# Layer 2 attention with products nobody reads between TensorE's own, and layer 3 feed-forward by halves

### What is the reference?

```python
def _L2_xattn_ref(x, cond, Wq, bq, Wkv, bkv, Wp, bp):      # 16 heads of 16
    q = (x @ Wq + bq).reshape(1, B * N, H, hd)
    kv = (cond @ Wkv + bkv).reshape(1, -1, 2, H, hd)
    q, k = _fq_sym(q * scale, axis=-1), _fq_sym(k, axis=-1)  # rounded to 8 bits
    v = _fq_sym(v, axis=2)
    attn = softmax(einsum('bhqd,bhkd->bhqk', q, k))
    attn = _fq_unsigned(attn, axis=-1)
    return einsum('bhqk,bhkd->bqhd', attn, v).reshape(B, N, C) @ Wp + bp

def _L3_ffn_ref(x, w_gate, w_up, w_down):                  # hidden width 1024
    # _mx_linear rounds both operands in blocks of 32 that share a power of two
    gate = _mx_linear(x, w_gate)
    up = _mx_linear(x, w_up)
    return _mx_linear(silu(gate) * up, w_down)
```

### Which lines change?

In layer 2's attention the bank that held the mixed values (128 of its 512 columns) gets a second part of 384 columns, `unread`. TensorE writes products of the identity and 384 columns of the keys there, three behind each piece of scores and two ahead of each mix, eleven a unit; behind the pieces they are left out in the round in which VectorE still has to read the bank (one unit in eight). The wait for that read is moved ahead of the mix's other wait. Nothing reads `unread`.

In layer 3's feed-forward the gate and up products, Silu and the product of both are made in halves of 512 columns, gate and up in turn. The rounding's last instruction, which multiplied by a constant and a broadcast scale in float32, becomes a product of two bf16 operands with the scale prepared by a new small instruction, and it is made in halves for the hidden values; transposes, copies and down products follow by halves, the last of the copies on VectorE between the two sums into X.

```diff
@@ -573,7 +573,7 @@
 
 MX_BLOCK = 32
 EXPONENT = 0x7F800000
-MX_LINKS = 7
+MX_LINKS = 8
 MX_W_ROUND, MX_W_LARGEST = ROUND * 2.0 ** -1, 6.0
 
 
@@ -594,8 +594,21 @@
 F8_LEAST = 2.0 ** -6
 
 
-def mx_round(nc, link, x, eighth, clipped, shared, out, largest):
-
+def mx_round(nc, link, x, eighth, clipped, shared, least, out, largest):
+
+
+    mx_scale(nc, link, x, eighth, clipped, shared, least, largest)
+    return mx_back(nc, clipped, least, out)
+
+
+def mx_back(nc, clipped, least, out):
+
+    split = lambda v: v.rearrange("p (b i) -> p b i", i=MX_BLOCK)
+    blocks = clipped.shape[1] // MX_BLOCK
+    return nc.vector.tensor_tensor(split(out), split(clipped), least[:, 0:blocks].unsqueeze(2).to_broadcast([P, blocks, MX_BLOCK]), ALU.mult)
+
+
+def mx_scale(nc, link, x, eighth, clipped, shared, least, largest):
 
     blocks = x.shape[1] // MX_BLOCK
     split = lambda v: v.rearrange("p (b i) -> p b i", i=MX_BLOCK)
@@ -606,9 +619,9 @@
     link(ts(low.bitcast(I32), low.bitcast(I32), EXPONENT, None, ALU.bitwise_and))
     link(ts(low, low, 0.25, 2.0 ** -126, ALU.mult, ALU.max))
     link(nc.vector.reciprocal(inv, low))
+    link(ts(least[:, 0:blocks], low, 1.0 / F8_LEAST, None, ALU.mult))
     link(stt(out=split(eighth), in0=split(x), scalar=F8_LEAST, in1=wide(inv), op0=ALU.mult, op1=ALU.mult, saturate=False))
     link(ts(clipped, eighth, largest * F8_LEAST, -largest * F8_LEAST, ALU.min, ALU.max))
-    return stt(out=split(out), in0=split(clipped), scalar=1.0 / F8_LEAST, in1=wide(low), op0=ALU.mult, op1=ALU.mult)
 
 
 
@@ -1931,6 +1944,7 @@
 
 
 L2_LAG = 2
+WARM_BETWEEN, WARM_MIX = 3, 2
 L2_TENSOR_ORDER = (("score", 1, 2), ("score", 2, 0), ("score", 2, 1), ("mix", -L2_LAG))
 L2_VECTOR_ORDER = (("find", 1, 2), ("largest", 1), ("move", 1), ("find", 2, 0), ("find", 2, 1), ("finish", -L2_LAG))
 L2_GROUP = 4
@@ -2071,7 +2085,9 @@
             r, rT = st.sb("r", [P, TURNS_OUT, T_KEYS], I16), st.sb("rT", [P, TURNS_OUT, NT_KEYS, P], I16)
             top, larger, shift = st.sb("top", [P, DEPTH, L2_PIECES]), st.sb("larger", [P, DEPTH]), st.sb("shift", [P, DEPTH])
             sums, total = st.sb("sums", [P, DEPTH, NT, L2_GROUP, L2_PIECES]), st.sb("total", [P, NT, L2_GROUP])
-            ps_s, ps_o = st.ps("ps_s", [P, L2_BANKS * L2_BANK]), st.ps("ps_o", [P, NT, L2_GROUP * HD])
+            ps_s, last_bank = st.ps("ps_s", [P, L2_BANKS * L2_BANK]), st.ps("last_bank", [P, L2_BANK])
+            ps_o = last_bank[:, 0:NT * L2_GROUP * HD].rearrange("p (n c) -> p n c", n=NT)
+            unread = last_bank[:, NT * L2_GROUP * HD:]
             names = ("s_made", "topped", "shift_made", "exp_made", "o_made", "summed", "out_made")
             s_made, topped, shift_made, exp_made, o_made, summed, out_made = (st.sem(s) for s in names)
             turned = [[st.sem(f"turned{p}{j}") for j in range(2)] for p in range(TURNS_OUT)]
@@ -2093,6 +2109,11 @@
 
                 @block.tensor
                 def _(pe):
+                    def keep_warm(count):
+
+                        for _ in range(count):
+                            nc.tensor.matmul(unread, env.identb[:], KT[:, 0, 0:unread.shape[1]], start=True, stop=True)
+
                     def score(m, k):
                         h, n = divmod(m, NT)
                         rows = slice(h % PAIR * BASE, (h % PAIR + 1) * BASE)
@@ -2103,15 +2124,19 @@
                             ins = nc.tensor.matmul(bank_of(bank, width)[:, c:c + L2_BANK], QT[rows, h // PAIR, n * P:(n + 1) * P],
                                                    KT[rows, h // PAIR, first + c:first + c + L2_BANK], start=True, stop=True)
                         ins.then_inc(s_made, 1)
+                        mixed = m - (1 if k == L2_PIECES - 1 else 2) - L2_LAG - 1
+                        if (mixed + 1) % (NT * L2_GROUP) > 0:
+                            keep_warm(WARM_BETWEEN)
 
                     def mix(m):
                         h, n = divmod(m, NT)
+                        group, of_group = divmod(h, L2_GROUP)
+                        if n == 0 and of_group == 0:
+
+                            pe.wait_ge(out_made, group)
+                        keep_warm(WARM_MIX)
                         for j in range(2):
                             pe.wait_ge(turned[m % TURNS_OUT][j], 16 * (m // TURNS_OUT + 1))
-                        group, of_group = divmod(h, L2_GROUP)
-                        if n == 0 and of_group == 0:
-
-                            pe.wait_ge(out_made, group)
                         for t in range(NT_KEYS):
                             ins = nc.tensor.matmul(ps_o[:, n, of_group * HD:(of_group + 1) * HD], rT[:, m % TURNS_OUT, t, :].bitcast(F16), V[:, t, h * HD:(h + 1) * HD], start=(t == 0), stop=(t == NT_KEYS - 1))
                         ins.then_inc(o_made, 1)
@@ -2548,12 +2573,13 @@
 
     H = a["L3_ffn_w_gate"].shape[0]
     HK = H // P
+    HALF, HKH = H // 2, HK // 2
     X, identb = env.X, env.identb
     upT, downT = env.l3f_up, env.l3f_down
     with Stage(nc, "l3f") as st:
         row_norm = RowNorm(st, "norm")
         xh, shared = st.sb("xh", [P, D]), st.sb("shared", [P, 2, H // MX_BLOCK])
-        eighth, clipped = st.sb("eighth", [P, H], F8), st.sb("clipped", [P, H], BF16)
+        eighth, clipped, least = st.sb("eighth", [P, H], F8), st.sb("clipped", [P, H], BF16), st.sb("least", [P, H // MX_BLOCK], BF16)
         xq = st.sb("xq", [P, DEPTH, D], BF16)
         xT = st.sb("xT", [P, DEPTH, KD, P], BF16)
         act_gate = st.sb("act_gate", [P, H])
@@ -2561,13 +2587,15 @@
         iq = st.sb("iq", [P, H], BF16)
         iT = st.sb("iT", [P, HK, P], BF16)
         ps_gate, ps_up = st.ps("ps_gate", [P, H]), st.ps("ps_up", [P, H])
-        ps_x = st.ps("ps_x", [P, KD, P], BF16)
-        ps_i = st.ps("ps_i", [P, HK, P], BF16)
+        ps_t = st.ps("ps_t", [P, 2, HK, P], BF16)
+        ps_x, ps_i = ps_t[:, :, 0:KD, :], ps_t[:, :, 0:HKH, :]
+        cols = lambda half: slice(half * HALF, (half + 1) * HALF)
+        blocks = lambda half: slice(half * HKH, (half + 1) * HKH)
         ps_y = st.ps("ps_y", [P, NT, 512])[:, :, 0:D]
         names = ("x_step", "i_step", "xq_made", "x_turned", "x_copied", "gate_made", "up_made", "silu_made", "inter_made", "iq_made",
-                 "i_turned", "i_copied", "y_made", "added")
+                 "i_turned", "i_copied", "last_copied", "y_made", "added")
         (x_step, i_step, xq_made, x_turned, x_copied, gate_made, up_made, silu_made, inter_made, iq_made,
-         i_turned, i_copied, y_made, added) = (st.sem(s) for s in names)
+         i_turned, i_copied, last_copied, y_made, added) = (st.sem(s) for s in names)
         X_LINKS = 1 + MX_LINKS - 1
         with st.block(clears=False) as block:
             @block.gpsimd
@@ -2581,21 +2609,24 @@
                 def round_x(n, p):
                     link = Steps(dve, x_step, n * X_LINKS)
                     link(row_norm.apply(nc, dve, xh[:], X, n))
-                    mx_round(nc, link, xh[:], eighth[:, 0:D], clipped[:, 0:D], shared, xq[:, p, :], 7.5).then_inc(xq_made, 1)
+                    mx_round(nc, link, xh[:], eighth[:, 0:D], clipped[:, 0:D], shared, least, xq[:, p, :], 7.5).then_inc(xq_made, 1)
                     assert link.count == X_LINKS
                     dve.wait_ge(xq_made, n + 1)
 
                 def round_inter(n):
-                    dve.wait_ge(silu_made, n + 1)
-                    dve.wait_ge(up_made, n + 1)
-                    nc.vector.tensor_tensor(inter[:], act_gate[:], ps_up[:], ALU.mult).then_inc(inter_made, 1)
-                    dve.wait_ge(inter_made, n + 1)
-                    if n > 0:
-                        dve.wait_ge(i_turned, n)
+                    for half in range(2):
+                        dve.wait_ge(silu_made, 2 * n + half + 1)
+                        dve.wait_ge(up_made, 2 * n + half + 1)
+                        nc.vector.tensor_tensor(inter[:, cols(half)], act_gate[:, cols(half)], ps_up[:, cols(half)], ALU.mult).then_inc(inter_made, 1)
+                    dve.wait_ge(inter_made, 2 * (n + 1))
                     link = Steps(dve, i_step, n * (MX_LINKS - 1))
-                    mx_round(nc, link, inter[:], eighth[:], clipped[:], shared, iq[:], 7.5).then_inc(iq_made, 1)
+                    mx_scale(nc, link, inter[:], eighth[:], clipped[:], shared, least, 7.5)
                     assert link.count == MX_LINKS - 1
-                    dve.wait_ge(iq_made, n + 1)
+                    for half in range(2):
+                        if n > 0:
+                            dve.wait_ge(i_turned, 2 * (n - 1) + half + 1)
+                        mx_back(nc, clipped[:, cols(half)], least[:, half * HALF // MX_BLOCK:], iq[:, cols(half)]).then_inc(iq_made, 1)
+                    dve.wait_ge(iq_made, 2 * (n + 1))
 
                 def add(n):
                     dve.wait_ge(y_made, n + 1)
@@ -2607,8 +2638,10 @@
 
                 for n in range(NT):
                     round_inter(n)
-                for n in range(NT):
-                    add(n)
```

(66 more changed lines are left out.)

### What did one profiled run look like?

The page is one execution under the profiler, slowest core; times in us unless marked ns, Lnnn a source line. Parts: engine busy times, 40 slices in busy tenths (PEclk is TensorE's granted clock), DMA queues, the critical chain, the costliest instruction groups (busy, mean ns, idle before and its releaser), DMA issues. The chain is left out here.

```text
span 657.2 us, 9763 instructions; the slowest of 8 cores (645.2 to 657.2 us)
## 1 busy us (share of the span) xinstructions
PE 528.5 (80%) x3196; PEld 372.3 (57%) x3196; DVE 469.3 (71%) x1172; ACT 384.1 (58%) x866; POOL 51.9 (8%) x80
## 2 busy tenths in 40 slices
PE   0799999977999988999996769867788774599743
PEld 0588888865587867788874358522222222166522
DVE  4588888875398887878854959358888882837465
ACT  6588888872426577754751232368898882425321
POOL 1122222210000000000002300100000000020000
PEclk9999999996999999999997889985555555759976
DMA  8502222301597433433614035109989993100000
GB/s 247 186 1 97 97 97 97 116 0 26 191 282 238 153 97 130 127 97 106 200 35 144 1 138 140 49 9 170 159 160 161 163 150 76 55 0 1 1 0 17
DMA packets 103074, 69.24 MB, mean 105 GB/s; under 512 B 72976, under 2 KB 98672, under 8 KB 101872
## 3 DMA queue, kind: packets, MB, share of 16 engines
q1 hardware_dynamic: 103024, 68.62, 39.9%
HBM read 51.57 MB, written 0.26 MB: 79 GB/s over the span
## 5 line engine op out<-in xcount | busy, mean ns | idle before, releaser
L2136 ACT ACTIVATE l2x_r<-l2x_ps_s,l2x_shift,l2x_q_scale 128x512 int16<-128x512 f32 (+1 forms) x96 | 87.5, 918 | 15.9 <-DVE l2x_shift L2167 14.9
L2151 DVE TENSOR_REDUCE l2x_top<-l2x_ps_s 128x1 f32<-128x512 f32 (+1 forms) x96 | 79.8, 863 | 14.3 <-PE l2x_ps_s L2103 13.7
L2103 PE MATMUL l2x_ps_s<-KT,l2x_QT 64*128 64x512 bf16 x128 | 66.8, 600 | 24.3 <-ACT l2x_r L2136 22.2
L343 PE MATMUL l0x_ps<-l0x_w_buf,KT 128*128 128x256 f32 (+1 forms) x256 | 51.4, 345 | 7.3 <-ACT KT L482 6.5
L1161 PE MATMUL l0f_ps_g<-HT,l0f_up 128*128 128x256 f32 (+1 forms) x188 | 49.7, 386 | 9.3 <-DVE l0f_hid L1205 6.6
L1173 PE MATMUL l0f_ps_y<-l0f_down,l0f_hid 128*128 128x256 f32 (+1 forms) x188 | 49.5, 386 | 1.5 <-DVE l0f_hid L1207 1.5
L1161 PE MATMUL l0f_ps_u<-HT,l0f_up 128*128 128x256 f32 (+1 forms) x188 | 48.2, 379 | 0.0
L343 PEld LDWEIGHTS l0x_ps<-l0x_w_buf,KT 128*128 128x128 f32 x256 | 40.8, 200 | 12.7 <-issue 5.7
L1202 DVE TENSOR_TENSOR l0f_hid<-l0f_hid,l0f_ps_u 128x256 f32<-128x256 f32 (+1 forms) x47 | 19.8, 420 | 36.3 <-ACT l0f_hid L1193 24.6
L1161 PEld LDWEIGHTS l0f_ps_g<-HT,l0f_up 128*128 128x128 f32 (+1 forms) x188 | 34.0, 189 | 19.1 <-issue 9.7
L2103 PEld LDWEIGHTS l2x_ps_s<-KT,l2x_QT 64*128 64x128 bf16 x128 | 10.3, 104 | 58.0 <-ACT l2x_r L2136 54.5
(11 more groups left out here) (463 smaller groups left out, 1179.5 us busy)
## 6 DMA issues: line engine op xcount, KB each, us to landing
l0f_up<-in_l0f_up SPq DMA_DIRECT2D x23, 512.0 KB, 4.3
l0x_w_buf<-in_l_w SPq DMA_DIRECT2D x8, 1024.0 KB, 6.5
l0f_down<-in_l0f_down SPq DMA_DIRECT2D x23, 256.0 KB, 4.5
l0x_p_buf<-in_l_p SPq DMA_DIRECT2D x8, 512.0 KB, 7.4
l3x_wo<-in_l3x_o SPq DMA_DIRECT2D x1, 2048.0 KB, 13.3
CT<-in_ctxT SPq DMA_DIRECT2D x1, 1792.0 KB, 20.7
l0f_stage<-in_L_ffn_w_gate SPq DMA_DIRECT2D x1, 1024.0 KB, 8.9
l1f_up<-in_l1f_upT SPq DMA_DIRECT2D x1, 1024.0 KB, 12.0
```

The costliest lines, as they stand in the source:

```text
L343: ins = mm(ps_ab[:, att, j:j + cnt, :], xs[:, LIN.index(lin), k, tile(m)], w[:, k, s0:s0 + cnt, :], start=(k == 0), stop=(k == KD - 1))
L2103: ins = nc.tensor.matmul(bank_of(bank, width)[:, c:c + L2_BANK], QT[rows, h // PAIR, n * P:(n + 1) * P], KT[rows, h // PAIR, first + c:fir ...
L2136: nc.scalar.activation(r[:, m % TURNS_OUT, first:first + width], bank_of(bank, width), ACT.Exp, scale=q_scale[:, n, h:h + 1], bias=shift[: ...
L2151: nc.vector.tensor_reduce(top[:, m % DEPTH, k:k + 1], bank_of(bank, width), AX.X, ALU.max).then_inc(topped, 1)
```

### What were the times without the change?

| | |
|---|---|
| time, median of 3 runs | 658.96 us (658.15 to 659.45) |
| the profiled execution | 659.16 us; span 657.2 us on its slowest core |
| spans of the eight cores | 645.2 to 657.2 us |
| mean granted clock of TensorE, by core | 0.842 to 0.863 |
| busy: PE, DVE, ACT | 528.5, 469.3, 384.1 us |
| three successive shifts of layer 2's attention start at (L2167) | 501.51, 504.39, 507.91 us |
| in layer 3's feed-forward, the first product into inter (L2591) starts at | 636.65 us |
| the last sum into X (L2602) starts at, and takes | 653.90, 0.48 us |

### What was expected?

The loop of bank, score, largest, shift and exponential was taken to bound layer 2's attention. From 659 us, 3 (loop), 1 (stages behind) and 3 (layer 3) came off, giving 652; predicted 652.5 us, 646.5 to 657.5.

### Did it help?

Run time went up by 4.9%.

The changed kernel takes 694.43 us (median; the profiled execution 694.61 us), the kernel before 659.21 us in the same comparison: 1.0488 times as long, 95% interval 1.0451 to 1.0525. It is 35 us slower, where 652.5 us was forecast. One run of each kernel, in which one die ran longer at a lower clock, is left out of the ratio.

The account below looks back on a forecast made before the run.

Parts of the forecast that it names:

- the stages behind: Stages after layer 2's attention: they begin at the higher TensorE clock, which gains 1 us.
- the length of a unit on TensorE: Layer 2's attention at 2.4 GHz: eleven products 1.76 us, scores 0.85, mix about 0.5, together 3.1 us, nearly the whole unit.
- the strongest way to the other side: Layer 2's attention: TensorE stays saturated, scores late behind unread products, 3.4 us a unit, costing 6 us, 661 us; slower 0.10.
- the clock: Layer 2's attention: unread products keep TensorE continuously busy, so 2.4 GHz is expected for most of the stage.
- Whether a faster TensorE shortens the loop: Layer 2's attention: at most 0.3 us a unit; after queueing behind unread work, 0.1 us a unit, 3 us.
- Layer 3's feed-forward: Halves hide some 2 us at the end, earlier product and bf16 save about 1.5, added instructions cost 0.6; net 3 us.

### Why was the prediction wrong?

**The cause of the outcome.** The products that nobody reads fill TensorE's queue, and the scores that VectorE and ScalarE wait for stand in that queue. With these products alone taken out of the changed kernel it took 1.0014 times the old time (0.9991 to 1.0038), and layer 2's attention its old 101.1 us from the first shift to the last; with them that stage took 115.2 to 141.2 us, depending on the core. On the slowest core that is 40.0 us more, of which the stages behind gave some 5 back: the 35 us by which the kernel is slower. Of these 40 us, some 10.5 are the full queue at 2.4 GHz: with unread products put into every round six cores took 111.6 us, all at 2.4 GHz, and no core lost the clock within the stage once it had it. The balance on the slowest core, 29.6 us, was lost at 1.2 GHz, where a unit takes 6.32 us instead of 3.66. The first 6.5 of them were lost at its start, where its first three steps took 15.8 us, against 9.3 on the six cores just named; the rest in the falls behind the rounds, one in eight, that leave out the nine unread products behind the pieces of scores. Why the clock falls behind some of these rounds and not behind others is not shown.

**The step that failed first: the length of a unit on TensorE.** I counted 1.76 us for eleven products, 0.85 for the scores and 0.5 for the mix, 3.1 us at 2.4 GHz, less than the 3.26 us of a unit before, and so a small gain. The round measured 3.66 us without a gap. Units with eight and with eleven products at 2.4 GHz (3.17 and 3.66 us) give 0.163 us a product and 1.87 us for the rest; the products were sized right (eleven are 1.79), the rest was 0.5 us too low. What I left out is a cost of each change between kinds of product: a piece of one score product held the queue for 0.31 us in the trace, not for the 0.21 that I worked out from its 512 columns, a piece of two for 0.53 and not 0.43, three unread products for 0.60 and not 0.48. Five such groups in a unit, each about 0.1 us longer, make up the 0.5. Each of them has a weight load (0.09 us for a piece of one product) that the profile shows beginning with the group and not ahead of it; that the 0.1 us go into it was not tested. I had named the full queue as the strongest way to the other side, at 3.4 us a unit and 661 us, and gave it too little of both.

**The step that failed worst: the clock.** I wrote that continuous work brings 2.4 GHz for most of the stage, and put the time at 1.2 GHz at nothing. The clock was granted, and lost again: on core 0 it is 0.87 between 487 and 490 us, beside waits of 0.56 and 0.66 us in the round without unread products, and 0.50 after. I had not asked what a unit costs while the clock is low. Units with five, eight and eleven products at 1.2 GHz (4.40, 5.36 and 6.32 us) give 0.32 us a product and 2.80 us for the rest. In the kernel before, at 1.2 GHz, TensorE was busy 8.24 of 10 us, some 2.7 us of a unit of 3.26, so it was not the bound; five products were enough to make it the bound, and eleven nearly doubled the unit. And the metric takes the slowest of eight cores: core 0 lost most, with twelve steps over 5 us, and sets the time, though cores 4 and 5 lost only 14 us in this stage.

**Whether a faster TensorE shortens the loop** was to give 0.1 us a unit. With eight unread products a unit, put into every round, the cores that held 2.4 GHz took 99.5 us for the stage, 1.6 us less than before, and there too the queue was full in most units, at 3.17 us. What the loop would take at 2.4 GHz with room in the queue stays open: no run held the clock without filling the queue.

**The stages behind** gained more than the 1 us that I gave them on the slowest core, 88.6 to 83.4 us from the last shift to layer 3's feed-forward, but other cores of the kernel before had 83.2 to 85.1 us already. With the unread products taken out three cores took 83 us and five 88.6 to 88.9; with the changed kernel all took 83.4 to 84.7. Why the slower sort is gone is not shown, so the 5 us were luck as far as the forecast goes.

**Layer 3's feed-forward** gained 1.1 us where I forecast 3. The end behind the rounding went from 4.13 to 2.73 us: 1.4 gained where I forecast 2, because the last tile's eight down products, 1.89 us, still start behind the copies. The start, as far as the end of the first tile's product into inter, went from 8.63 to 8.27. In between it lost 0.6, from 11.90 to 12.53: the product of two bf16 operands, which I took for cheaper, takes 1.29 us in its two halves against 1.23 before (unsplit, for x, 0.43 against 0.42 or 0.43), and the new instruction that prepares the scale takes 0.2 a tile. 1.1 us is 0.17% and can't be told from nothing in the times.

### What carries over to other kernels?

Work that only keeps an engine's clock up must be counted twice before it is added: at the high clock against the time that the loop leaves free, with the queue time of each change between kinds of product read from a trace, and at the low clock, where it runs until the clock rises and after every fall. If at the low clock it makes that engine the bound, a single core that misses the high clock sets the time of all. Here eight products just fitted at 2.4 GHz (3.17 us of 3.26) and cost 2.1 us a unit on a core that stayed at 1.2 GHz; the gain to be had on the others was 1.6 us for the whole stage.

### What did the runs show of the hardware that was not expected?

A busy share of 10.00 of 10 us in TensorE's records does not say that the clock rises: with five products a unit it was 10.00 at 0.50 from 500 to 510 us, and core 1 stayed at 0.50 from 444 to 566 us. With eight, put into every round, core 0 stayed at 0.50 for the whole stage while core 3, with the same program, held 1.00: the same instructions ran at either level, 10.00 of 10 us busy at both. The six cores that began the stage at 2.4 GHz kept it. Of the two whose clock fell within the first microsecond of the stage one stayed low, and the other, core 6, rose near 541 us, some 100 us after the fall. Every core waits 1.89 us ahead of the stage, those two and the others alike, so that wait does not tell them apart; what does is not shown. By the lengths of the units a product with 384 columns takes 0.163 us at 2.4 GHz and 0.32 at 1.2, but what is left of a unit beside these products only went from 2.80 to 1.87 us: the doubled clock took a third off it, not half.
